# Steps and slots replaced by one written-out program for each engine, a new PSUM bank table, and D times x on GpSimd

**Profile.** How to read it: one execution, slowest core, us unless ns; L and a number is a source line. 1 busy time by engine, 2 the same in 40 slices (tenths; PEclk the granted TensorE clock), 3 DMA queues, 4 the chain that set the end, 5 groups by cost and what they waited for, 6 DMA issues and landing times.

```text
span 217.5 us, 3918 instructions
## 1 busy us (share of the span) xinstructions
PE 165.7 (76%) x1482; PEld 123.9 (57%) x1482; DVE 130.8 (60%) x236; ACT 110.0 (51%) x233; POOL 97.9 (45%) x112
## 2 busy tenths in 40 slices
PE   0359285954688794965999699996998799599954
PEld 0247164743464562744667488792977487567653
DVE  1699999494648964447632448665574549543431
ACT  3318282599454535271497784673269135812410
POOL 0129990649010502540642244496249526933541
PEclk9999978896758889698599999997999699969985
DMA  6993200000000000000000000000100000010000
GB/s 221 382 388 137 104 34 5 20 16 0 2 5 8 2 10 0 18 5 7 0 9 4 0 2 11 0 5 9 51 0 0 27 24 3 0 48 3 0 26 26
DMA packets 7537, 8.76 MB, mean 40 GB/s; under 512 B 2928, under 2 KB 6192, under 8 KB 7520
## 3 DMA queue, kind: packets, MB, share of 16 engines
q1 hardware_dynamic: 7088, 8.00, 10.8%
q10 hardware_dynamic: 432, 0.52, 0.7%
HBM read 7.27 MB, written 1.25 MB: 39 GB/s over the span
## 4 chain that ended last, share of the span: by engine, by line
PE 33%; DVE 23%; ACT 17%; issue 14%; POOL 8%; DMA 2%; SPq 0%; DVEq 0%; POOLq 0%; ACTq 0%
PE bank L522 10%; DVE xbc L1048 7%; PE bank L566 5%; PE bank L636 3%; ACT xdiag L896 3%; PE bank L671 3%; ACT skipped L834 3%; PE bank L649 2%; POOL fuse_lo L402 2%; PE bank L580 2%; DMA x_sb<-in_x 2%; DVE xdt L1083 2%; PE bank L658 2%; PE bank L613 2%; POOL sz L426 2%
## 5 line engine op out<-in xcount | busy, mean ns | idle before, releaser
L1147 DVE TENSOR_TENSOR mix<-bank,btcb 128x512 f32<-128x512 f32 x32 | 22.0, 689 | 31.8 <-ACT bank L903 31.8
L1048 DVE SCALAR_TENSOR_TENSOR xbc<-bank,par,xbc 128x511 f32<-128x511 f32 (+2 forms) x36 | 25.6, 744 | 7.7 <-ACT xbc L816 7.2
L426 POOL TENSOR_TENSOR sz<-skipped,sz 128x512 f32<-128x512 f32 x8 | 10.2, 1280 | 37.4 <-DVE skipped L1156 37.4
L903 ACT ACTIVATE bank<-bank 128x512 f32<-128x512 f32 x32 | 18.5, 580 | 16.7 <-PE bank L613 16.7
L402 POOL TENSOR_TENSOR fuse_lo<-fuse,fuse_hi 128x256 fp32r<-128x256 f32 x24 | 17.4, 729 | 13.7 <-ACT fuse_hi L879 13.6
L896 ACT ACTIVATE xdiag<-xdt 64x256 f32<-64x256 f32 x32 | 13.3, 415 | 18.4 <-DVE xdt L1083 17.8
L522 PE MATMUL bank<-xn_hi,w_hi 128*128 128x512 f32 x44 | 18.5, 509 | 5.2 <-ACT decay_all L851 3.0
L416 POOL TENSOR_TENSOR xn<-state,decay_all 128x512 f32<-128x512 f32 x12 | 12.7, 1059 | 17.5 <-DVE state L1099 12.0
L671 PE MATMUL bank<-woT,sz 128*128 128x256 f32 x64 | 17.7, 423 | 2.2 <-POOL sz L426 2.2
L580 PE MATMUL bank<-down_q,fuse_hi 128*128 128x256 f32 x48 | 13.9, 313 | 6.4 <-DVE ffn L1166 5.8
L507 PE MATMUL bank<-const,xbc 128*128 128x128 f32 x40 | 8.8, 326 | 11.4 <-ACT xbc L857 4.4
(11 more groups left out here) (129 smaller groups left out, 429.7 us busy)
## 6 DMA issues: line engine op xcount, KB each, us to landing
x_sb<-in_x SPq DMA_DIRECT2D x4, 256.0 KB, 6.1
out<-x_sb SPq DMA_DIRECT2D x8, 128.0 KB, 1.7
xbc<-in_gate_w SPq DMA_DIRECT2D x1, 768.0 KB, 7.4
xbc<-in_up_w SPq DMA_DIRECT2D x1, 768.0 KB, 9.4
sz<-in_down_w SPq DMA_DIRECT2D x1, 768.0 KB, 12.4
at_s<-in_seg_s SPq DMA_DIRECT2D x2, 304.0 KB
at_l<-in_seg_l SPq DMA_DIRECT2D x2, 304.0 KB
mix<-in_w_x SPq DMA_DIRECT2D x1, 512.0 KB, 6.0
```

The source lines that it names most:

```text
L426: pool.tensor_tensor(sz[:, b, :, cols], skipped[:, n % 2, :, :], sz[:, b, :, cols], ALU.mult).then_inc(y_ready, 1)
L903: act.activation(src[:, :], src[:, :], ACT.Exp).then_inc(seg_exp, 1)
L1048: dve.scalar_tensor_tensor(out=xbc[:, b, i, k:S], in0=src[:, 0:S - k], scalar=convw[:, i, TAPS - 1 - k:TAPS - k], in1=xbc[:, b, i, k:S], o ...
L1147: dve.tensor_tensor(mix[:, n % 2, GM * q:GM * (q + 1), :], bank_of("seg", 4 * n + q)[:, :].rearrange("p (g t) -> p g t", g=GM), cb.unsquee ...
```

**Old kernel.**

| | before |
|---|---|
| median of 3 runs | 218.2 us |
| the profiled execution, time | 219.78 us |
| its span | 217.5 us |
| instructions | 3918 |
| DVE busy | 130.8 us |
| ACT busy | 110.0 us |
| mean granted TensorE clock | 0.882 of full speed |
| HBM read, written | 7.27 MB, 1.25 MB |

**Task.**

```python
DIM, H, N, HID, P, K = 256, 32, 128, 512, 16, 4          # I = 768 for the FFN
xn = layernorm(x)
# Mamba branch
z, xBC, dt = split(xn @ W_in.T, [HID, 2 * HID + 2 * N])
xBC = silu(causal_conv(xBC, conv_w) + conv_b)            # 4 taps
xs, B, C = split(xBC, [HID, HID + N])
dt = clip(softplus(dt + dt_bias), 0.001, 0.1);  dA = dt * -exp(A_log)
# per chunk: dA_cs = cumsum(dA) in the chunk
y_intra = einsum(CB, exp(dA_cs[l] - dA_cs[s]) masked, dt, xs)
state   = prev * exp(dA_chunk) + einsum(exp(dA_last - dA_cs), dt, xs, B)
y_inter = einsum(C, exp(dA_cs), prev)
y = (y_intra + y_inter + xs * D) * silu(z)
y = y * rsqrt(mean(y * y) + 1e-6) * norm_w
attn = y @ W_out.T
# FFN branch, weights rounded to float8_e4m3
ffn = ((silu(xn @ q(gate_w) * gate_scale) * (xn @ q(up_w) * up_scale)) @ q(down_w)) * down_scale
out = x + attn + ffn
```

**Modification.** STEPS, SLOTS, the unit tables and every `slot` function go. Helpers are cut into single instructions or small parts (`tap`, `spread_x(n, e, j)`, `within_chunks(n, m)`, `chunk_state(c)`, `out_projection(n, half)`), each with its own waits, and each engine's program is a list of calls. The first dozen FFN units stand before the scan's first tiles, and the projections of both batches and the units are mixed. BANKS is a new table in which the kinds of users are mixed in every bank. D times x goes from four ScalarE activations for each tile to one GpSimd product. GpSimd rounds all three FFN weights first and clears xdiag after that. The amount of matmul work is the same.

```diff
-STEPS = range(-1, 8)
-SLOTS = 5
-UNITS_IN_STEP = {3: (0, 1, 1, 1, 1), 4: (2, 1, 1, 1, 1), 5: (2, 1, 1, 1, 1), 6: (2, 1, 1, 1, 1), 7: (1, 1, 0, 0, 0)}
-CONV_AT = {-4: 0, -2: 1, 0: 2, 3: 3, 6: 4, 8: 5}
-Z_AT = {13: 0, 14: 2, 15: 3}
-Z_ALSO_AT = {13: 1}
 BANKS = [
-    [("xn_0", 0), ("conv_3", 0)]
-    + [job for n in range(8) for job in (("s", 2 * n + 1), ("y", n)) if job not in (("s", 7), ("s", 15))],
...
-    [("conv_4", 0), ("xn_1", 1), ("z_3", 0)] + [("seg", 4 * n + q) for n in range(8) for q in (0, 2)]
-    + [("squares", 7)],
...
+    [("xn_0", 0), ("conv_5", 0), ("dt", 0), ("conv_4", 1), ("cs", 0), ("s", 0), ("conv_2", 1), ("xtok", 2),
+     ("seg", 4), ("gu", 14), ("s", 4), ("gu", 15), ("seg", 8), ("y", 2), ("inter", 3), ("seg", 16), ("seg", 18),
+     ("seg", 20), ("seg", 22), ("s", 12), ("out", 4), ("seg", 31)],
...
+    [("conv_2", 0), ("dt", 1), ("gu", 4), ("conv_1", 1), ("s", 2), ("seg", 7), ("down", 2), ("squares", 7)],]
...
+            def d_times_x(n):                                   # GpSimd
+                b, t = divmod(n, NT)
...
+                pool.wait_ge(silu_done, NV * (b + 1))
+                if n >= 2:
+                    pool.wait_ge(y_ready, n - 1)
+                pool.tensor_tensor(skipped[:, n % 2, :, :], xbc[:, b, 0:NM, t * P:(t + 1) * P],
+                                   by_head(dcol, [P, NM, P]), ALU.mult).then_inc(skip_ready, 1)
...
-            def d_times_x(n):                                   # ScalarE
-                b, t = divmod(n, NT)
-                cols = slice(t * P, (t + 1) * P)
-                act.wait_ge(silu_done, NV * (b + 1))
-                if n >= 2:
-                    act.wait_ge(y_ready, n - 1)
-                for m in range(NM):
-                    act.activation(skipped[:, n % 2, m, :], xbc[:, b, m, cols], ACT.Copy,
-                                   scale=dcol[:, m:m + 1]).then_inc(skip_ready, 1)
...
+            convolved(5, 0)                                     # TensorE, from its list
+            turn_xn(1, 1, 3)
+            gates(1, 0)
+            dt_projection(0)
+            gates(2, 0)
+            convolved(0, 1)
+            gates(3, 0)
+            convolved(1, 1)
+            gate_up(0)
+            gates(0, 1)
+            gate_up(1)
+            turn_dt(0)
+            dt_projection(1)
+            gate_up(2)
+            convolved(2, 1)
+            gate_up(3)
+            cumulative_da(0)
+            gate_up(4)
+            down(0)
+            turn_tokens(0)
...
+            gate_up(10)
+            segments(0, 0)
+            down(8)
+            gate_up(11)
+            chunk_state(0)
...
+            within_chunks(7, 1)
+            down(18)
+            within_chunks(7, 2)
+            down(19)
+            within_chunks(7, 3)
+            down(20)
+            turn_inter(7)
+            out_projection(6, 0)
+            out_projection(6, 1)
+            down(21)
+            sum_of_squares(6)
+            down(22)
+            down(23)
+            out_projection(7, 0)
+            sum_of_last_squares()
+            out_projection(7, 1)
...
+            exp_dt(0)                                           # ScalarE, from its list
+            log_dt(0)
+            silu_conv(1, 0)
+            silu_z(0, 0)
...
+            last_tap(1, 1)
+            gate(0)
+            silu_conv(4, 0)
+            fuse_high(0)
+            silu_conv(5, 0)
+            gate(1)
+            gate(2)
+            exp_dt(1)
```

More of the change, by code:

```diff
@@ L446, in zero_inter @@
                 pool.memset(inter[0:LC, b * NT % 2, :], 0.0).then_inc(inter_zero, 1)
[L448 to L454, removed]
+            zero_inter(0)
             reciprocal_std(0)
-            round_weights(0, gate_nat, gate_q, gate_in)
             reciprocal_std(1)
@@ L489, in _ @@
-            gated(NN - 1)
-            slot(SLOTS * NN)
-            reciprocal_rms(NN - 1)
+            for i in range(3):
+                add_magic(0, i)
+            for i in range(3):
+                take_magic(0, i)
+            for i in range(3):
+                add_magic(1, i)
+            for i in range(3):
+                take_magic(1, i)
+            for i in range(3):
+                add_magic(2, i)
+            for i in range(3):
+                take_magic(2, i)
+            clear_xdiag()
@@ new lines, in _ @@
+            fuse_low(0)
+            d_times_x(0)
+            d_times_x(1)
+            for i in range(1, 4):
+                fuse_low(i)
+            cs_low(0)
+            for i in range(4, 9):
+                fuse_low(i)
+            decayed_x(0)
+            fuse_low(9)
+            fuse_low(10)
+            decayed_state(1)
+            fuse_low(11)
+            decayed_x(1)
+            decayed_state(2)
+            fuse_low(12)
+            decayed_state(3)
+            gated(0)
+            decayed_x(2)
@@ new lines, in _ @@
+            sum_quarters(0)
+            sum_halves(0)
+            decayed_state(4)
+            d_times_x(2)
+            fuse_low(13)
+            fuse_low(14)
+            cs_low(1)
+            decayed_state(5)
+            reciprocal_rms(0)
+            gated(1)
+            add_ffn(0)
+            sum_quarters(1)
+            fuse_low(15)
+            sum_halves(1)
+            fuse_low(16)
+            d_times_x(3)
+            fuse_low(17)
+            reciprocal_rms(1)
+            add_ffn(1)
@@ new lines, in _ @@
+            decayed_x(3)
+            decayed_state(6)
+            decayed_x(4)
+            gated(2)
+            zero_inter(1)
+            sum_quarters(2)
+            decayed_state(9)
+            sum_halves(2)
+            fuse_low(18)
+            d_times_x(4)
+            gated(3)
+            decayed_x(5)
+            sum_quarters(3)
+            decayed_state(10)
+            sum_halves(3)
+            reciprocal_rms(2)
+            d_times_x(5)
+            decayed_state(11)
+            decayed_x(6)
@@ new lines, in _ @@
+            decayed_state(12)
+            gated(4)
+            reciprocal_rms(3)
+            sum_quarters(4)
+            decayed_state(13)
+            sum_halves(4)
+            decayed_x(7)
+            d_times_x(6)
+            add_ffn(2)
+            decayed_state(14)
+            fuse_low(19)
+            gated(5)
+            add_ffn(3)
+            fuse_low(20)
+            sum_quarters(5)
+            sum_halves(5)
+            reciprocal_rms(4)
+            d_times_x(7)
+            reciprocal_rms(5)
@@ L494, in _ @@
+            add_ffn(4)
+            gated(6)
+            fuse_low(21)
+            sum_quarters(6)
+            fuse_low(22)
+            sum_halves(6)
+            fuse_low(23)
+            add_ffn(5)
+            gated(7)
+            reciprocal_rms(6)
+            add_ffn(6)
+            add_ffn(7)
+            reciprocal_rms(7)
         @block.tensor
@@ new lines, in within_chunks @@
+            def within_chunks(n, m):
+                to = claim("y", n) if m == 0 else bank_of("y", n)
+                if m == 0:
+                    pe.wait_ge(xdiag_ready, 4 * n + 4)
+                pe.wait_ge(mix_ready, 4 * n + m + 1)
+                for e in range(2):
+                    for i in range(GM):
+                        g = m * GM + i
+                        at = m * P + e * LC
+                        pe.matmul(to[32 * i:32 * (i + 1), at:at + LC],
+                                  xdiag[:, n % 2, e, 32 * g:32 * (g + 1)],
+                                  mix[:, n % 2, g, e * LC:(e + 1) * LC],
+                                  start=(m == 0 and e == 0), stop=False, skip_group_check=True)
@@ new lines, in _ @@
+            gate_up(2)
[5 more added lines that the diff above has]
+            turn_tokens(0)
+            down(1)
+            gate_up(5)
+            down(2)
+            gate_up(6)
+            down(3)
+            gate_up(7)
+            down(4)
+            sums_of_da(0)
+            gate_up(8)
+            down(5)
+            gate_up(9)
+            down(6)
+            convolved(3, 1)
+            down(7)
@@ new lines, in _ @@
+            within_chunks(0, 2)
+            from_state(1)
+            segments(0, 3)
+            turn_dt(1)
+            gates(1, 1)
+            chunk_state(2)
+            within_chunks(0, 3)
+            gates(2, 1)
+            turn_inter(0)
+            from_state(2)
+            turn_tokens(2)
+            from_state(3)
+            tokens_of_b(2)
+            segments(1, 0)
+            chunk_state(3)
+            cumulative_da(1)
+            gate_up(13)
+            out_projection(0, 0)
@@ new lines, in _ @@
+            out_projection(0, 1)
+            gate_up(14)
+            segments(1, 1)
+            from_state(4)
+            segments(1, 2)
+            within_chunks(1, 0)
+            segments(1, 3)
+            sum_of_squares(0)
+            gates(3, 1)
+            within_chunks(1, 1)
+            chunk_state(4)
+            within_chunks(1, 2)
+            down(12)
+            within_chunks(1, 3)
```

(474 more changed lines are left out.)

683 lines of the change are left out of this document (273 added, 410 removed).

**After the run.** The kernel now needs 14.9% less time.

The changed kernel takes 185.36 us, median of 4 runs (185.21 to 187.38), against 218.0 us (217.51 to 220.23) before: a ratio of 0.851, 95% interval 0.845 to 0.858, 32.6 us less. The profiled execution took 187.38 us, with a span of 185.6 us. The ratios leave out executions more than 1.5% above the fastest of the same kernel, the medians take all, and where the two part the text says so.

The account below looks back on a forecast made before the run. The prediction took the kernel to be bound by order more than by any engine. From 218.2 us it subtracted 16 of returned idle time and added 1 for ScalarE changes: 203 us, range 192 to 214.

Parts of the forecast that it names:

- Bound by order more than by any engine: Kernel before, where the change acts: TensorE, the busiest engine, works 165.7 of 217.5 us and is idle 51.8 us.
- The sum: TensorE's idle time: first 20 us stay; some 9 us return in 20:60, 3 in 60:100, 4 behind, together 16.
- The strongest way to slower: Scan starts some 20 us later, its eight steps stay near 19 us each: about 225 us; slower had chance 0.11.
- D times x gives back 2 us and takes as much: Moving D times x: about 2 us returned on ScalarE, as much taken on GpSimd, whose eight products were put at 1280 ns each.
- More changes of ScalarE's table cost 1 us: ScalarE: more changes between Silu and Exp or Tanh, each a 1.28 us chain piece, taken as 1 us net.

**Why it became faster, and why the prediction was right in kind and too small.**

The main cause is the new order of the calls, together with the bank table that goes with it: TensorE stopped waiting for results. Its idle time fell from 51.8 to 25.3 us, which is 26.5 of the 31.9 us between the two spans, and it now holds 72% of the chain instead of 33%. Three measurements split the 33 us. With the FFN branch left out of both kernels the old order took 188.5 us and the new one 166.5, so 22 us are in the order of the rest (with the bank table and D times x on GpSimd among it), and 11 us in how the FFN units are fitted in. In the old steps, twelve units moved early, each with its down projection three slots behind instead of two, brought 10.2 us; D times x on GpSimd brought 5.3 us alone and 5.2 on top of the early units. With all of these in the old steps the kernel took 203.1 us. The remaining 17.8 us belong to the finer order and the new bank table.

How these two divide was not tried. The trace of the kernel at 203.1 us leans to the order. TensorE waited there 5.0 us for the part of y that comes from the states (inter, which it turns into y's bank), 4.5 for the sums of squares, 4.5 for the first batch's Silu and 2.2 for the last gating, and in the changed kernel none of these is above 0.6 us. They are waits for results, which a bank table doesn't shorten by itself. Its waits for a bank to be read add up to some 8 us. This is a reading of one trace, not an experiment.

Point by point:

- *Bound by order more than by any engine.* Right. With the units left out, TensorE was busy 130.6 and 130.5 us in the two orders, and the spans were 186.4 and 164.7 us.
- *The sum: the first 20 us stay, and of the 40.8 us idle behind them 16 come back.* This is the step that failed. Of the 40.8 us 31.5 came back: 10.8 between 20 and 60 us, where 9 were forecast, 7.6 between 60 and 100, where 3 were, and 13.1 behind 100 us, where 4 were (the same stretch doesn't hold the same work in both kernels). And 5.0 were lost in the first 20. The forecast took a share of each stretch and gave no reason for its size; behind 100 us it left three quarters of the waits in place. The runs showed that the waits of the tiles themselves go too: with the FFN branch left out of both kernels, the gatings of tiles 3 to 7 came 8.7 us apart instead of 11.0, and all of the 21.7 us between those spans was idle time of TensorE. With the units in, they came 10.4 us apart instead of 18.3; most of that is units that are gone from there, as 21 of them ran behind the gating of tile 3 before and 5 do now.
- *The strongest way to slower, steps that stay 19 us long behind a start 20 us later.* It didn't happen. The first gating came 8.6 us later, and the eight gatings 12.4 us apart on average instead of 18.0. Even in the old steps they came 16.6 us apart once twelve units had moved early. What those early units did bring was another loss: with each down projection two slots behind, TensorE waited 15.4 us for the units' own chain, and the kernel took 211.8 us.
- *D times x gives back 2 us and takes as much.* Mis-sized. In the old order the move was worth 5.3 us; in the new order, putting it back cost 1.9. The product took 1.04 us on GpSimd (1.05 in the changed kernel), not the 1.28 of the gating that it was sized by.
- *More changes of ScalarE's table cost 1 us.* The table loads doubled, from 8 to 16, which is 10.2 us more on ScalarE and as much as D times x took off it. Three of them, 3.8 us, stand on the changed kernel's chain between 34 and 40 us, ahead of the Silu that frees the z projection's bank; TensorE waited 2.1 us for that bank. What the loads cost in all wasn't measured alone.
- *The clock.* The sum had no term for it. It rose from 0.88 to 0.99, and TensorE's busy time fell by 5.4 us. How much of that fall the clock made is open: with the units early and their down projections later in the old steps, TensorE was busy 159.9 us at a clock of 0.90. It is not the main cause: filling six waits of the old order with idle matmuls raised it to 0.92 and brought 1.9 us.

What the lost 5.0 us in the head are can be read off ScalarE's rows of the changed kernel. Its list has the high part of W_z ahead of the high part of xn, so it sits through the z weights' transfer while TensorE, done with the transposes, waits 6.7 us for xn_lo, where it had waited 2.2:

```profile
7.67 1.15 ACT L1015 ACTIVATE w_hi<-mix 128x512 fp32r<-128x512 f32 x2 [2.40 <-DMA mix<-in_w_x]
14.38 1.15 ACT L1015 ACTIVATE w_hi<-mix 128x512 fp32r<-128x512 f32 x2 [5.56 <-DMA mix<-in_w_z]
15.43 1.06 ACT L1023 ACTIVATE xn_hi<-bank 128x512 fp32r<-128x512 f32 x2
```

In the old order the high part of xn began at 10.16 us. The other order wasn't tried in the new kernel.

**What to carry to other kernels.**

When an engine in the middle of the chain is idle a quarter of the time and every other engine too, take the idle time as a property of the call order, and price a new order by the work that is left (here TensorE's 160 us) and the waits that you can name in the new lists, not by a share of the old waits. Here 25 us of waits remained, 16 of them in the first 20 us, and that was known only from the trace. Filler with a chain of its own is filler only if its second half stands several calls behind its first: one slot more, with a bank table drawn for it, was worth 3.5 us here. Leaving a branch out of both kernels is a cheap way to tell whether a new order gained by placing that branch or without it.

**What the runs showed of the hardware.**

A change of ScalarE's table (L1040 and L1045 here, the rows without a tile) took 1.28 us and nothing beside it. These are two of three in a row on the chain of the changed kernel (start us, us, what), with 0.01 to 0.02 us between a piece and the next:

```profile
34.45 1.28 ACT L1040
35.73 0.01 issue
35.75 0.68 ACT dtA L1040
36.43 0.02 issue
36.45 1.28 ACT L1045
37.73 0.01 issue
37.74 0.63 ACT dtA L1045
```

The Trainium skill, "ScalarE: Activation LUTs", section "What ACT_TABLE_LOAD costs", gives about 1283 ns for the load and about 1380 ns of drain besides. This case's trace agrees with the first figure; the drain doesn't show here, and the measurement decides. The same page's "Rules for kernel authors" advises finishing one table set before switching. Here the kernel with 16 loads was 32.6 us faster than the one with 8, with ScalarE free for 39% of the span; whether fewer loads in the same order would be faster still was not tried.

TensorE ran the same call, a projection of six matmuls, at two speeds. These are a piece of the chain before, the kernel before from 50 to 55 us (columns as in the earlier trace rows), and a piece of the changed kernel's chain:

```profile
54.25 2.68 PE bank L522 x6
...
50.00:55.00 5.00, 2.89 (x19) 2.30 (x20) 1.65 (x2) 4.95 (x10) 4.11 (x4) 0.53 0.00 0
...
46.56 1.39 PE bank L592 x6
```

The slow one came 3 us behind a wait of 4.45 us for silu, which ended at 51.12 us, and the granted clock of 50:55 was 0.53, close to the lower level of 1.2 GHz. Around the fast one, from 45 to 50 us, TensorE was busy throughout and the clock was 1.00. The Trainium skill, "TensorE: Matmul & The Clock Gate", section "What's actually happening", names the levels 1.2 and 2.4 GHz and ties them to how busy the engine has been; the trace agrees.
